# Item numbers by two independent bounds and a join in two parts, in a recommender kernel

**Profile.** One profiled execution on the slowest core, in us unless ns is written; L12 is line 12 of the kernel. 1 busy time (PEld: TensorE's weight loads), 2 busy tenths in 40 slices (PEclk: granted clock), 3 DMA queues, 4 the chain that ended last, 5 costly groups with the idle time before them and its releaser, 6 DMA issues.

```text
span 202.5 us, 3016 instructions; the slowest of 8 cores (202.1 to 202.5 us)
## 1 busy us (share of the span) xinstructions
PE 196.7 (97%) x1124; PEld 157.5 (78%) x1124; DVE 161.5 (80%) x212; ACT 158.1 (78%) x217; POOL 1.4 (1%) x9
## 2 busy tenths in 40 slices
PE   7998899999999999999999999999999999999994
PEld 2477778788888888888888899878778787878883
DVE  5999988997899777877778516787888889797970
ACT  5999989977777777767877356588989898898961
POOL 2000000000000000000000000000000000000000
PEclk9999999999999999999999999999999999999999
DMA  3999999999999999999999999999999999997223
GB/s 75 303 329 295 330 337 281 372 343 333 342 287 337 316 359 334 334 330 328 327 313 336 331 351 330 340 349 320 342 333 325 308 324 309 296 301 287 108 106 125
DMA packets 17207, 61.38 MB, mean 303 GB/s; under 512 B 2172, under 2 KB 2831, under 8 KB 16936
## 3 DMA queue, kind: packets, MB, share of 16 engines
q1 hardware_dynamic: 15006, 54.63, 83.8%
q10 hardware_dynamic: 2186, 6.55, 8.2%
HBM read 54.70 MB, written 6.48 MB: 302 GB/s over the span
## 4 chain that ended last, share of the span: by engine, by line
PE 86%; DVE 10%; DMA 1%; ACT 1%; issue 0%; DVEq 0%; ACTq 0%
PE psum L697 44%; PE psum L818 12%; PE psum L822 11%; PE psum L819 11%; DVE lo_word L540 4%; DVE hi_word L530 3%; DVE lo_word L556 2%; PE psum L801 2%; PE psum L795 2%; PE psum L784 2%; PE psum L686 2%; DMA raw_ids<-ids 1%; PE psum L721 1%; ACT no_item L338 0%; DVE hi_word L549 0%
## 5 line engine op out<-in xcount | busy, mean ns | idle before, releaser
L574 DVE TENSOR_TENSOR low<-raw,high 128x1024 fp32r<-128x1024 f32 x81 | 98.8, 1221 | 6.7 <-ACT high L377 5.8
L377 ACT ACTIVATE high<-raw 128x1024 fp32r<-128x1024 f32 x81 | 85.8, 1060 | 23.2 <-PE psum L697 17.4
L697 PE MATMUL psum<-high,weight 128*128 128x512 f32 x196 | 53.0, 391 | 0.2 <-DVE weight L561 0.2
L697 PE MATMUL psum<-low,weight 128*128 128x512 f32 x196 | 52.7, 389 | 0.0
L697 PEld LDWEIGHTS psum<-high,weight 128*128 128x128 f32 x196 | 36.6, 188 | 8.2 <-ACT counts L346 0.7
L697 PEld LDWEIGHTS psum<-low,weight 128*128 128x128 f32 x196 | 36.8, 188 | 7.7
L818 PE MATMUL psum<-high,weight 128*128 128x512 f32 (+1 forms) x100 | 39.2, 392 | 0.0
L822 PE MATMUL psum<-high,weight 128*128 128x512 f32 (+1 forms) x100 | 38.5, 385 | 0.0
L819 PE MATMUL psum<-low,weight 128*128 128x512 f32 (+1 forms) x100 | 38.5, 385 | 0.0
L568 DVE CAST weight<-counts 128x256 fp32r<-128x256 uint8 x47 | 13.7, 291 | 13.0 <-ACT high L377 12.7
L574 DVE TENSOR_TENSOR low<-raw_extra,high 128x1024 fp32r<-128x1024 f32 (+1 forms) x18 | 20.7, 1154 | 3.5 <-ACT high L377 3.2
(11 more groups left out here) (69 smaller groups left out, 83.0 us busy)
## 6 DMA issues: line engine op xcount, KB each, us to landing
raw<-emb SPq DMA_DIRECT2D x49, 512.0 KB, 14.0
raw<-w_proj SPq DMA_DIRECT2D x32, 512.0 KB, 19.3
raw_extra<-w_proj SPq DMA_DIRECT2D x16, 512.0 KB, 14.2
logits<-stage ACTq DMA_DIRECT2D x11, 512.0 KB, 8.7
wgate_sb<-w_gate SPq DMA_DIRECT2D x1, 2048.0 KB, 19.8
wrec_sb<-w_rec SPq DMA_DIRECT2D x1, 1024.0 KB, 22.1
logits<-stage ACTq DMA_DIRECT2D x2, 256.0 KB, 2.2
raw_extra<-w_proj SPq DMA_DIRECT2D x2, 212.0 KB, 21.2
```

The source lines that it names most:

```text
L377: nc.scalar.activation(high[:, u % PARTS, 0:width(u)], raw_of(u)[:, 0:width(u)], ACT.Copy).then_inc(high_ready, 1)
L574: nc.vector.tensor_tensor(low[:, u % PARTS, 0:width(u)], raw_of(u)[:, 0:width(u)], high[:, u % PARTS, 0:width(u)].bitcast(F32), ALU.subtract)\
L697: last = nc.tensor.matmul(to, weight[:, u % PARTS, t, which, :], part[:, u % PARTS, t * HID:(t + 1) * HID], start=tile == 0 and part is hi ...
```

**Starting point.**

| what | value |
|---|---|
| measured time, median of 3 | 204.34 us (204.30 to 204.46) |
| the profiled execution: span of the slowest core | 202.5 us (its cores 202.1 to 202.5) |
| mean granted TensorE clock of the cores | 0.998 to 1.000 |
| TensorE busy | 196.7 us, 97% |
| VectorE busy | 161.5 us, 80% |
| ScalarE busy | 158.1 us, 78% |
| HBM traffic over the span | 302 GB/s |

**Computes.**

```python
mask = (sequence_ids != 0)[..., None]                       # ids [1024, 200], 0 is padding
gathered = item_embeddings[jnp.clip(sequence_ids - 1, 0)]   # table [12500, 512]
seq_emb = jnp.where(mask, gathered, 0.0)
denom = jnp.maximum(mask.sum(axis=1), 1).astype(seq_emb.dtype)
pooled = seq_emb.sum(axis=1) / denom
user_rep = pooled @ W_rec.T + b_rec
retrieved = item_embeddings[retrieved_indices].mean(axis=1) # indices [1024, 50]
concat = jnp.concatenate([user_rep, retrieved], axis=1)
gate = jax.nn.sigmoid(concat @ gate_W.T + gate_b)
fused = gate * user_rep + (1.0 - gate) * retrieved
logits = fused @ proj_W.T + proj_b                          # [1024, 12500]
```

**Patch.** Before, VectorE found what to add to a negative id, joined it in, and clamped in a third operation that also needed a mark from ScalarE (a square, then a relu) for padding; padding became a word that matches no item. After, two operations on VectorE read the loaded ids and not each other (what to add if negative; the id held between two bounds), and one operation joins them, first for the 48 columns of group 0 and then for the other 208. The split is in the same two parts. Padding becomes item 0, whose embedding row is zero, and the row that stood there moves to index 12501. ScalarE's two operations, with a semaphore each, are gone. The first filler run has 27 matmuls for 31.

```diff
--- before.py
+++ after.py
@@ -28,7 +28,7 @@
 RETR_WEIGHT = 256
 FP8_ONE, FP8_RETR_WEIGHT = 0x3C, 0x5C
 
-NO_ITEM = 63 << 8
+BEFORE_FIRST = ITEMS + 1
 
 
 
@@ -51,7 +51,7 @@
 LATE_TABLES = range(TABLES - TABLE_SLOTS, TABLES)
 
 
-WARM_UP, BETWEEN, KEEP_BUSY = 31, {0: 4, 1: 4, 2: 4}, 2
+WARM_UP, BETWEEN, KEEP_BUSY = 27, {0: 4, 1: 4, 2: 4}, 2
 NCOL = 512
 NBLK = -(-ITEMS // NCOL)
 LAST_COLS = ITEMS - (NBLK - 1) * NCOL
@@ -91,7 +91,7 @@
 assert 4 * EXTRA * 2 * HID + 2 * (BIAS_COLS + 3 * BIAS_N) <= 2 * G * ONEHOTS * 2 * (LO_WORDS + HI_WORDS)
 
 EARLY = (2 * 2 * G * ONEHOTS * (LO_WORDS + HI_WORDS) + 2 * (LO_WORDS + SIDE * HI_WORDS + P + DUP * 2 * ROWS)
-         + (3 * 4 + 5 * 2) * 2 * ROWS + 2 * HI * ROWS)
+         + (3 * 4 + 4 * 2) * 2 * ROWS + 2 * HI * ROWS)
 SPARE = EARLY - 4 * (EXTRA * 2 * HID + STAGE * 2 * NCOL + 2 * HID + 5 * KT * ROWS) - 2 * (BIAS_COLS + 3 * BIAS_N)
 
 
@@ -157,8 +157,8 @@
         is_hist = sb("is_hist", [P, 1], F32)
         is_retr = sb("is_retr", [P, 1], F32)
         wrap = sb("wrap", [P, 1], F32)
-        bad_hist = sb("bad_hist", [P, 1], F32)
-        minus_bad = sb("minus_bad", [P, 1], F32)
+        lowest = sb("lowest", [P, 1], F32)
+        highest = sb("highest", [P, 1], F32)
         word_factor = sb("word_factor", [P, 1], F32)
         word_shift = sb("word_shift", [P, 1], F32)
         length = sb("length", [P, 1], F32)
@@ -175,8 +175,7 @@
             lo_runs = sb("lo_runs", [P, 2 * ROWS, DUP], U16, early)
             raw_ids = sb("raw_ids", [P, 2 * ROWS], I32, early)
             from_end = sb("from_end", [P, 2 * ROWS], F32, early)
-            square = sb("square", [P, 2 * ROWS], F32, early)
-            no_item = sb("no_item", [P, 2 * ROWS], BF16, early)
+            inside = sb("inside", [P, 2 * ROWS], F32, early)
             mask = sb("mask", [P, 2, ROWS], BF16, early)
             item = sb("item", [P, 2 * ROWS], U16, early)
             lo_id = sb("lo_id", [P, 2 * ROWS], U16, early)
@@ -243,10 +242,10 @@
         ramps_ready = sem("ramps_ready")
         dve_step = sem("dve_step")
         mask_ready = sem("mask_ready")
-        bad_ready = sem("bad_ready")
-        square_ready = sem("square_ready")
-        no_item_ready = sem("no_item_ready")
+        bounded = sem("bounded")
+        items_found = sem("items_found")
         lo_split = sem("lo_split")
+        hi_split = sem("hi_split")
         lo_spread = sem("lo_spread")
         hi_compared = sem("hi_compared")
         lo_compared = sem("lo_compared")
@@ -329,15 +328,6 @@
                                      lo_id[:, cols].unsqueeze(2).broadcast_to([P, cols.stop - cols.start, DUP]),
                                      ACT.Copy).then_inc(lo_spread, 1)
 
-            def mark_no_item():
-
-                act.wait_ge(ids_loaded, 16)
-                nc.scalar.activation(square[:, :], raw_ids[:, :], ACT.Square).then_inc(square_ready, 1)
-                act.wait_ge(bad_ready, 2)
-                act.wait_ge(square_ready, 1)
-                nc.scalar.activation(no_item[:, :], square[:, :], ACT.Relu, scale=minus_bad[:, :], bias=bad_hist[:, :])\
-                    .then_inc(no_item_ready, 1)
-
             def take_table(i):
 
                 _, first, stop = TABLE_SPANS[i]
@@ -416,9 +406,9 @@
             act.wait_ge(ramps_ready, 2)
 
             nc.scalar.activation(sigmoid_out[:, :], ones[:, 0:1], ACT.Sigmoid)
-            mark_no_item()
             act.wait_ge(lo_split, 1)
             spread_lo(cols_of(0))
+            act.wait_ge(lo_split, 2)
             spread_lo(slice(cols_of(0).stop, 2 * ROWS))
             for g in range(GROUPS):
                 if g in ACT_GROUPS:
@@ -496,23 +486,27 @@
                 ins.then_inc(dve_step, 1)
                 dve.wait_ge(dve_step, steps[0])
 
-            def find_items():
-
+
+
+            def bound_ids():
 
                 dve.wait_ge(ids_loaded, 16)
-                then(nc.vector.tensor_scalar(from_end[:, :], raw_ids[:, :], 0.0, wrap[:, :], ALU.is_lt, ALU.mult))
-
-                dve.wait_ge(square_ready, 1)
-                then(nc.vector.scalar_tensor_tensor(raw_ids[:, :], raw_ids[:, :], is_retr[:, :], from_end[:, :],
-                                                    ALU.add, ALU.add))
-                dve.wait_ge(no_item_ready, 1)
-                then(nc.vector.scalar_tensor_tensor(item[:, :], raw_ids[:, :], float(ITEMS), no_item[:, :],
-                                                    ALU.min, ALU.max))
-
-            def split_items():
-
-                nc.vector.tensor_scalar(lo_id[:, :], item[:, :], P - 1, None, ALU.bitwise_and).then_inc(lo_split, 1)
-                then(nc.vector.tensor_scalar(hi_id[:, :], item[:, :], -P & 0x3FFF, None, ALU.bitwise_and))
+                nc.vector.tensor_scalar(from_end[:, :], raw_ids[:, :], 0.0, wrap[:, :], ALU.is_lt, ALU.mult)\
+                    .then_inc(bounded, 1)
+                nc.vector.tensor_scalar(inside[:, :], raw_ids[:, :], lowest[:, :], highest[:, :], ALU.max, ALU.min)\
+                    .then_inc(bounded, 1)
+
+            def find_items(cols):
+
+                nc.vector.scalar_tensor_tensor(item[:, cols], inside[:, cols], is_retr[:, :], from_end[:, cols],
+                                               ALU.add, ALU.add).then_inc(items_found, 1)
+
+            def split_items(cols):
+
+                nc.vector.tensor_scalar(lo_id[:, cols], item[:, cols], P - 1, None, ALU.bitwise_and)\
+                    .then_inc(lo_split, 1)
+                nc.vector.tensor_scalar(hi_id[:, cols], item[:, cols], -P & 0x3FFF, None, ALU.bitwise_and)\
+                    .then_inc(hi_split, 1)
 
             def count_ids():
 
@@ -522,6 +516,7 @@
 
             def compare_hi(g):
 
+                dve.wait_ge(hi_split, 1 if g == 0 else 2)
                 if g >= ONEHOTS:
 
                     dve.wait_ge(table_ready, group_tables(g - ONEHOTS)[-1] + 1)
@@ -587,16 +582,24 @@
 
             dve.wait_ge(ramps_ready, 1)
             then(nc.vector.tensor_scalar(is_hist[:, :], row_i[:, :], float(TILE_HIST), None, ALU.is_lt))
-            then(nc.vector.tensor_scalar(wrap[:, :], is_hist[:, :], float(-ITEMS), float(ITEMS), ALU.mult, ALU.add))
-            nc.vector.tensor_scalar(is_retr[:, :], is_hist[:, :], -1.0, 1.0, ALU.mult, ALU.add)
-            nc.vector.tensor_scalar(bad_hist[:, :], is_hist[:, :], float(NO_ITEM), None, ALU.mult).then_inc(bad_ready, 1)
-            nc.vector.tensor_scalar(minus_bad[:, :], is_hist[:, :], float(-NO_ITEM), None, ALU.mult).then_inc(bad_ready, 1)
+            nc.vector.tensor_scalar(wrap[:, :], is_hist[:, :], float(BEFORE_FIRST + 1 - ITEMS), float(ITEMS),
+                                    ALU.mult, ALU.add)
+            nc.vector.tensor_scalar(lowest[:, :], is_hist[:, :], float(ITEMS - 1), float(-ITEMS), ALU.mult, ALU.add)
+            nc.vector.tensor_scalar(highest[:, :], is_hist[:, :], 1.0, float(ITEMS - 1), ALU.mult, ALU.add)
+            then(nc.vector.tensor_scalar(is_retr[:, :], is_hist[:, :], -1.0, 1.0, ALU.mult, ALU.add))
             then(nc.vector.tensor_scalar(word_shift[:, :], is_hist[:, :], float((FP8_ONE - FP8_RETR_WEIGHT) << 8),
                                          float(FP8_RETR_WEIGHT << 8), ALU.mult, ALU.add))
 
             then(nc.vector.tensor_scalar(word_factor[:, :], word_shift[:, :], -255 / 256 / P, None, ALU.mult))
-            find_items()
-            split_items()
+            bound_ids()
+            first, rest = cols_of(0), slice(cols_of(0).stop, 2 * ROWS)
+            dve.wait_ge(bounded, 2)
+            find_items(first)
+            find_items(rest)
+            dve.wait_ge(items_found, 1)
+            split_items(first)
+            dve.wait_ge(items_found, 2)
+            split_items(rest)
             dve.wait_ge(ramps_ready, 4)
             compare_hi(0)
             for g in range(GROUPS):
@@ -840,8 +843,8 @@
 
     emb = x["L0_rec_item_embeddings"]
     emb_p = np.zeros((HI * P, HID), emb.dtype)
-    emb_p[0] = emb[0]
     emb_p[1:1 + ITEMS] = emb
+    emb_p[BEFORE_FIRST] = emb[0]
     emb_p = np.ascontiguousarray(emb_p.reshape(E_UNITS, 2, P, HID).transpose(0, 2, 1, 3)).reshape(E_UNITS, P, 2 * HID)
 
     w_rec = np.ascontiguousarray(x["L0_rec_W_rec"].T.reshape(KT, P, HID).transpose(1, 0, 2))
```

**Estimate beforehand.** VectorE's serial preparation was taken to bound the start of the matmul stream; moving the first compare from 4.94 to 4.44 us saves 0.5 us, with nothing from fillers or removed marking, giving 203.84 us, range 203.55 to 204.25.

**Outcome.** New time over old: 0.9984, so close to no change.

Before and after, timed side by side:

| | before | after |
|---|---|---|
| time, median | 204.46 us | 204.18 us |
| ratio, 95% interval | | 0.9984 (0.9977 to 0.9992) |
| the profiled execution, slowest core's span | 202.5 us | 202.2 us |
| its cores | 202.1 to 202.5 us | 201.6 to 202.2 us |
| mean granted TensorE clock of the cores | 0.998 to 1.000 | 0.997 to 1.000 |

The account below looks back on a forecast made before the run.

Parts of the forecast that it names:

- The preparation lies on the path, and all of it arrives: Opening before the embedding matmuls: waits stay on VectorE from the first compare, so what it wins before 4.94 us moves everything forward.
- The sum, 2.00 to 1.50 us: VectorE from from_end at 2.94 us to the first compare: compare expected near 4.44 instead of 4.94, 0.5 us off the path.
- the 0.08: Start of the second join behind the first on VectorE: first expected near 3.65 us, second at 3.73, ending near 4.15.
- Its removed marking gives nothing more: ScalarE in the opening: its spread of the first part is done before the compare ends; removing its marking adds nothing further.
- Four fewer fillers neither delay nor leave a hole, and earn nothing: TensorE's first fillers: four fewer end 0.84 us earlier, near 9.65, about when words are ready; nothing beyond the 0.5 us.
- group 0 is not what the later groups wait for: First table matmuls after the fillers: later groups do not wait for group 0, so its earlier start earns nothing extra.
- The fallback to the slower pace: TensorE idles around the table groups, falls to 0.43 us against 0.21, tables come late: about 204.9 us; slower given 0.09.

**Why the prediction was right, and which steps of it were off.**

The prediction was 203.84 us from 204.34, 0.5 us faster; measured were 0.33 us (0.16 to 0.47), 0.9984 of before. The direction and the path held. The size was too large by about half, since the new sequence was priced 0.15 us too short, and the forecast did not say what part of the gain was the wait for ScalarE: the runs show that it was all of it.

**The main cause.** The kernel before made VectorE wait for ScalarE, which marked the padding with a square and a relu. That wait, and the extra tensor that the mark brought into the last operation, were the 0.35 us. With the mark alone removed from the kernel before, and its three dependent operations kept, the first compare came 1.63 us after the first operation on the ids, for 2.00 before and 1.65 with the whole change, and the kernel took 0.43 and 0.36 us less than before in two comparisons. With the mark's wait put back into the changed kernel, it was 2.08 us and the time that of before (0.08 us less, within the spread). So the wait for the mark is what the change removed, and the independent bounds and the two parts were not needed for the gain. What lets the mark go is that padding becomes item 0 with a row of zeros. The kernel with only the mark removed leaves out negative history ids, for which it takes the zeros; the whole change handles them, at 1.65 us for 1.63.

**The preparation lies on the path, and all of it arrives: right.** The chain of waits runs from the first compare through VectorE to the embedding product. A kernel with one operation on VectorE for the item numbers (it leaves out the join, the shift of the retrieved ids and negative ids) has two operations fewer there than before. Its compare came 1.15 us earlier, the last matmul of the embedding product's high half started at 116.3 us for 117.4, and the time fell by 1.16 and 1.05 us. In the changed kernel 0.35 us less of preparation gave 0.36 us at the last eviction. The streamed weights kept the DMA engines at a share of 1.00 between 28 and 120 us, but TensorE did not wait for them: it was busy for 91.8 to 92.0 of these 92 us on every core, before and after. The kernel loads the weights ahead into 16 and more slots.

**The sum, 2.00 to 1.50 us: mis-sized, 1.65 measured.** The forecast went step by step through the new sequence, in us behind the first operation. The second bound was put at 0.27 and started there. The first join was put at 0.71 and started at 0.71, but by two misses that cancelled: the bound was to end at 0.62 and ended at 0.68, and the wait of a dependent operation was put at 0.1 and was 0.03. The step that failed is the next one. The two joins were put at 0.50 us together and took 0.61 to 0.62. The second was expected 0.08 us behind the first; the two take 0.27 and 0.43 us by themselves, so it started 0.18 to 0.19 behind (0.61 - 0.43). That is 0.11 of the 0.15 us, and most of the rest lies between the second join and the second split (0.50 us for 0.47). The second split then stood at 1.40 for 1.26, and the compare at 1.65 for 1.50. The forecast had no row for the 0.08; in the changed kernel 0.08 us is the pitch of the two 48-column uint16 operations of the split, which are of another kind. The Trainium skill (Vector Engine (DVE) Microarchitecture Reference, section 5.2) gives 1.0417 ns for a column and about 75 ns for an instruction; by that, 48 columns are an estimated 0.125 us, still less than the 0.19 seen, while the two bounds follow each other by 0.27, which is 256 columns without the extra.

**"Its removed marking gives nothing more": true of the sum, and it hides the cause.** The forecast named ScalarE's mark as what held the last operation, priced the new sequence as a whole, and said that the removed marking gave nothing beyond it. So it never asked how much of the gain needed the new sequence. Against the kernel with only the mark removed, independence starts the second operation 0.12 us earlier (0.27 behind the first, for 0.39), and that is used up by the join behind it, which reads three operands and takes 0.48 us on all columns where the plain clamp took 0.29: with the bounds independent and all columns in one part the split started 1.23 us behind the first operation, with the three dependent operations 1.24. Two parts put the compare at 1.65 for 1.70 in one part, but that 0.05 us may belong to the order of two waits ahead of the compare, which was not tried by itself. Net of it all, the new sequence is 0.02 us longer than the old one without the mark. The Trainium skill (VectorE: DVE Perf Modes, "The DRAIN you can't avoid") has it that an operation that is not held starts before its predecessor has drained; the trace agrees, 0.27 us behind one of 0.35. The Trainium skill's rule on the same page ("Rules for kernel authors"), to minimize the number of operations and not of semaphores, would favour one part over two; here two parts were 0.05 us faster than one with the same order of waits, and whether one part is slower with the other order is open.

**Four fewer fillers neither delay nor leave a hole, and earn nothing: nearly right.** They were expected to end near 9.65 us; the forecast's own rows give 9.85 (10.69 less 0.84), and on the slowest core they ended at 9.42. A hole of 0.38 us opened, from 9.42 to 9.80, and the pace of the first tables stayed (2.40 us for 2.39). With 31 put back the embedding product started at the same distance and the time was 0.31 us under before, for 0.33; the first tables started at 10.62 at the latest there. But on three of sixteen cores of the kernel without the mark, with 31 fillers, they started at 10.71 to 10.76, and the embedding product 0.15 to 0.23 us late, with ScalarE's chain behind the late fillers as the path. So "group 0 is not what the later groups wait for" holds only while its tables are not that late. Fewer fillers guard the gain; they don't make it. The fallback to the slower pace, told as the strongest way to the other side, did not come.

**The odds.** A gain of over 0.2% was given 0.60; 0.16% came, under that bound. With the sum at 0.35 us, 0.17%, the bound of 0.41 us would have been seen as out of reach.

**What to carry to other kernels.**

When a change takes a wait for another engine off a serial path and rearranges the operations in the same edit, cost the old sequence without the wait first: here that alone was the whole gain, and the rearrangement added 0.02 us (it is what keeps negative history ids right). Price short operations from rows of the same kind and width, as the pitch between two short ones differed more than twofold here (0.08 us from a 48-column mask of bits to the next one, 0.19 from a 48-column join to the next). After shortening one engine's chain, look at what had been just under it: here the end of the fillers, which took over on three of sixteen cores of the kernel without the mark.

**What the runs showed of the hardware.**

- The fillers start at 1.16 us but end at different moments on the cores of one execution, since the moment when they go from 0.43 to 0.21 us each differs: in the kernel before it is near 4.1 on core 5 and 7.0 on core 1, and the 31 end at 9.42 and 10.86. The granted clock is shown as 1.00 on either side of it (2.4 to 4.0 and 4.2 to 7.0 us on both cores), so the pace of the fillers tells more here than that column. The Trainium skill (TensorE: Matmul & The Clock Gate, "What's actually happening") says that this moment varies from run to run; these traces agree, and show it between cores of the same run.
- In the kernel without the mark a dependent VectorE operation started 0.04 us after the end of the one it reads (3.29 to 3.33, 3.81 to 3.85). In the kernel before, with a second wait for ScalarE's square, it was 0.10 (3.28 to 3.38), though the square had ended at 3.27. The compare of the one-part kernel started 0.11 after it (4.49 to 4.60), that of the kernel without the mark 0.03 (4.54 to 4.57). Both have two waits ahead of them, in another order; whether that order makes the 0.08 us was not tried.
- The same clamp took 0.29 us with two constants and 0.43 with a constant and a tensor, 256 columns each.
